# Another interleaving string for the six step lists of a four-layer cross-attention kernel

### What is the reference?

```python
x = _L0(x, ctx)   # q,k,v projections 256->1024, 16 heads of 64, mask, softmax, out projection, + x, layernorm
x = _L1(ctx, ctx, x)  # 16 heads of 16, softmax, out projection, + x, layernorm, FF 256->1024->256, + , layernorm
x = _L2(x, ctx)   # 16 heads of 16, out projection, + x, layernorm
x = _L3(x, ctx)   # layernorm, masked self-attention, +; layernorm, cross-attention, +; layernorm, FF, +
```

### Which lines change?

The string `ORDER` is replaced; the lists, the steps, their operations and the waits are written as before. The number of digits of each kind is the same, so the same steps run, in another alternation; inside each list their order is kept. Which of the three banks a step uses, which `wide` buffer a unit of scores uses, and the counts that the waits compare with all follow from the string. The first eight and the last 18 digits are the same in both strings.

```diff
 ORDER = (
-    "0000012002312022121122122320322201332302220321332032132210323312232132032223231232133303031330433330"
-    "3433415100010000010050000000511110101112210201110212112210221022022222110133031433311304133130350333"
-    "3304101010101101101510000100501000000000011100112101121210212112120110210222022122112330311033033131"
-    "3303103333031411011414510000000000000000055111011101102211201021222102011221202212224011033310131333"
-    "1013331303333351144100100001000000550000011111011011012220101221121200122122022222011013331133033131"
-    "33301330333010101010111111"
+    "0000012021130212221202212302022231033230222323312032122313233102321323320232123123322303031330433330"
+    "3433415011000010000000005000511110110101221120021122112002122210212222041101333101333314033331103333"
+    "0301015101011014101101000010500000000005011110101121101121210012121220120222022221121303130330113330"
+    "3103313333031411011154415000000000000000050110101012212011102221210221110112221204221210133031313330"
+    "1133331303330431514100100010500000000005011110110121012112001222201102222012122212001103133113333101"
+    "33331033333010101010111111"
 )
```

### What did one profiled run look like?

The page is one execution under the profiler, slowest core; times in us unless marked ns, Lnnn a source line. Parts: engine busy times, 40 slices in busy tenths (PEclk is TensorE's granted clock), DMA queues, the critical chain, the costliest instruction groups (busy, mean ns, idle before and its releaser), DMA issues.

```text
span 7749.9 us, 113388 instructions
## 1 busy us (share of the span) xinstructions
PE 6491.7 (84%) x38532; PEld 4507.4 (58%) x38532; DVE 3719.1 (48%) x8554; ACT 3305.1 (43%) x6864; POOL 213.0 (3%) x492
## 2 busy tenths in 40 slices
PE   6888888888888888888888888888888888888888
PEld 4566565665656655566555665556655565555655
DVE  4445544454444544445444454544545445454444
ACT  3344443444444444444444444444444444444444
POOL 0000000000000000000000000000000000000000
PEclk9899998999999999999999999999999999999999
DMA  2111111111111111111111111111111101111011
GB/s 84 41 27 36 38 28 38 27 37 37 31 36 27 40 34 32 34 27 40 34 32 34 27 40 34 32 34 27 40 36 31 36 25 40 35 31 38 23 40 37
DMA packets 321593, 271.58 MB, mean 35 GB/s; under 512 B 70112, under 2 KB 319616, under 8 KB 320928
## 3 DMA queue, kind: packets, MB, share of 16 engines
q1 hardware_dynamic: 320928, 263.27, 13.8%
HBM read 31.04 MB, written 8.39 MB: 5 GB/s over the span
## 4 chain that ended last, share of the span: by engine, by line
PE 68%; DVE 10%; issue 8%; ACT 6%; SPq 4%; POOL 2%; DMA 2%; DVEq 0%; ACTq 0%; POOLq 0%
PE misc L565 29%; PE wide L655 6%; PE acc L590 6%; PE misc L740 5%; PE misc L573 4%; PE misc L685 3%; PE acc L627 3%; SPq L485 3%; PE wide L611 2%; DVE neg_max L991 2%; PE misc L707 2%; ACT probs L816 2%; PE wide L650 2%; PE misc L750 2%; DVE probs L1017 1%
## 5 line engine op out<-in xcount | busy, mean ns | idle before, releaser
L991 DVE TENSOR_REDUCE neg_max<-misc 128x2 f32<-128x512 f32 x2048 | 1294.1, 687 | 469.0 <-PE misc L740 463.5
L740 PE MATMUL misc<-k_st,q_st 128*128 128x512 f32 x2048 | 1032.9, 564 | 299.0 <-ACT k_st L867 70.2
L807 ACT ACTIVATE probs<-wide 128x1024 f32<-128x1024 f32 x768 | 781.5, 1028 | 611.2 <-PE wide L655 400.6
L655 PE MATMUL wide<-q_st,k_st 128*128 128x256 f32 x4096 | 830.6, 330 | 9.5 <-ACT probs L804 4.7
L740 PEld LDWEIGHTS misc<-k_st,q_st 128*128 128x128 f32 x2048 | 437.0, 227 | 583.9 <-issue 200.1
L655 PEld LDWEIGHTS wide<-q_st,k_st 128*128 128x128 f32 x4096 | 664.1, 203 | 146.6 <-issue 74.5
L590 PE MATMUL acc<-probs,v_aug 128*32 128x256 f32 x8192 | 600.6, 391 | 0.3
L573 PE MATMUL misc<-ident,rows 128*128 128x128 f32 x1536 | 266.2, 300 | 264.9 <-DVE rows L1051 125.2
L897 ACT ACTIVATE x_t<-misc,cols 128x256 f32<-128x256 f32 x384 | 195.5, 560 | 670.3 <-PE misc L573 670.3
L816 ACT ACTIVATE probs<-wide,top 128x256 f32<-128x256 f32 x1024 | 470.7, 479 | 24.6 <-DVE top L1007 24.6
L1007 DVE TENSOR_REDUCE top<-wide 128x2 f32<-128x512 f32 x512 | 329.2, 685 | 231.5 <-PE wide L611 230.8
(11 more groups left out here) (124 smaller groups left out, 10685.3 us busy)
## 6 DMA issues: line engine op xcount, KB each, us to landing
k_st<-inner SPq DMA_DIRECT2D x1536, 64.0 KB, 2.0
q_st<-inner SPq DMA_DIRECT2D x1536, 64.0 KB
k_st<-few_rows SPq DMA_DIRECT2D x64, 256.0 KB, 3.9
rows<-in_ctx SPq DMA_DIRECT2D x32, 256.0 KB, 2.8
y_t<-in_x SPq DMA_DIRECT2D x32, 256.0 KB, 3.0
out<-rows SPq DMA_DIRECT2D x32, 256.0 KB, 2.2
q_st<-neg_max_rows SPq DMA_DIRECT2D x256, 8.0 KB
mask<-in_mask SPq DMA_DIRECT2D x33, 64.0 KB, 6.3
```

The source lines that it names most:

```text
L655: ins = mm(wide[w][:, h2, j, :], k_st[s][:, 2 * p + j, keys], q_st[s][:, p, :], start=a != SA and j == 0, stop=True, skip_group_check=True)
L740: ins = mm(misc[b][:, :, :], q_st[s][:, p, qt * P:qt * P + P], k_st[s][:, 2 * p:2 * p + 2, :], start=a != SA, stop=True)
L807: ins = fn(probs[w][:, :, :, :], wide[w][:, :, :, :], ACT.Exp, scale=SCALE[a])
L991: ins = v.tensor_reduce(neg_max[s][:, qt, p:p + 9:8], misc[b][:, :, :], AX_X, ALU.max, negate=True)
```

### How fast was the old version?

| what | value |
|---|---|
| median of 3 runs | 7757.23 us (7740.73 to 7758.37) |
| profiled execution, its own time | 7751.7 us |
| its span | 7749.9 us |
| mean granted TensorE clock | 0.933 |
| TensorE busy | 6491.7 us, 84% |
| VectorE busy | 3719.1 us, 48% |
| ScalarE busy | 3305.1 us, 43% |

### Faster or slower?

Change in run time: -1.6%.

The kernel with the new string takes 7637.34 us (median of 4 runs, 7627.09 to 7655.59) against 7757.8 us for the kernel before (median of 4 runs, 7740.73 to 7762.99): 120 us less, a ratio of 0.9842 with a 95% interval from 0.9824 to 0.9861.

A forecast was written before the change was run, and what follows sets the result against it. TensorE was taken to bound the kernel, with only its idle time movable. A quarter of 438.9 us of waits saved, 110 us, less half given back, left 55 us net: 7757 - 55 = 7702 us, range 7610 to 7785 us.

The forecast's parts named there:

- What bounds the kernel: TensorE bounds the kernel, busy 408 us in a stretch of 485 us, about one turn; this work stays, apart from the clock.
- the idle 77 us a turn: Time in which TensorE stands still, roughly 77 us a turn over 16 turns; only this can move.
- five kinds of waits: TensorE's waits on softmax scaling, layernorm rows (two) and q's movement (two), 438.9 us together; a quarter taken as saved.
- The wait for the softmax's scaled probabilities: Layer 0's softmax, scaled by VectorE before its transposition: 134.8 us of waits, counted within the 438.9 us.
- the layernorm's rows: TensorE's waits for rows from the layernorm: 125.2 and 65.8 us, counted within the 438.9 us.
- the moved q: Waits for the movement of q into its stacked form: 77.5 and 35.6 us, counted within the 438.9 us.
- the first softmax steps and their transpositions: In layer 0, the new string puts XT, V0 and a unit of scores between them, where it had V0 and XT.
- The two shares: A quarter of 438.9 us saved, 110 us; half given back in new waits for banks and VectorE, 55 us net.
- The wait at the loop's seam: Context load, once a turn, 117.7 us in 16 waits: can't be reached, as first eight and last 18 digits stay.
- The way to the other side: One more idle stretch a turn lowers the granted clock: about 80 us, 7837 us; chance of slower by over 0.3%: 0.17.

### Why the prediction had the direction right, and the size and the waits wrong

**The main cause.** Only the order of the steps changed, and with it how long TensorE stands still: 1258 us before and 1143 us after. These 115 us are the measured 120 us, as near as the varying clock lets one say; a second profile of the new order had 1145 us idle, of which some 8 us are missing records. 69 of the 115 us lie in layer 0 and 46 us in the passes behind it. With the new order in layer 0 alone the kernel took 7680 us, 80 us less than before. With the new order behind it alone it took 7750 us, 10 us less.

**What bounds the kernel: right.** The forecast said that TensorE's work would stay and only the idle 77 us a turn could move. The matmuls are the same 38532, and 115 us of idle time went where the time fell by 120 us. For parts of the new order alone the two didn't go together as well, as told below.

**Which waits can be reached: a step that failed.** The forecast took five kinds of waits, 438.9 us in all, and held that a quarter of them would go and half of that come back. Together they are 75.4 + 215.3 + 0 + 46.4 + 102.7 = 439.8 us after: as a group they lost nothing. The wait for the softmax's scaled probabilities fell from 134.8 to 75.4 us, but that for the layernorm's rows went from 191.0 to 215.3 us and that for the moved q from 113.1 to 149.1 us. All other waits were put at nothing, without a reason. Without these five, the context load and a wait of 45 us once at the start, 656 us were idle before and 538 us after: 118 us less. Among them are the max steps' waits for ScalarE's and VectorE's parts of k and q, 47 us before the max steps for which the profile shows no releaser ("issue"), the scores' wait for their buffer (33.2 to 15.2 us) and the product's wait for the transposed probabilities (43.7 to 30.7 us). A wait that moves to another step changes its name in such a list. By step, the idle time before the max steps' matmuls fell from 299.0 to 198.7 us, and that before the transpositions of rows rose from 264.9 to 375.9 us, so behind layer 0 much was moved and 46 us gained.

**Where in layer 0: a step that missed.** The one place that the forecast named is the first softmax steps and their transpositions, which have more steps between them in the new string. The turn's first transposition is there. It didn't wait before, 0.00 us in the mean of 16 turns. What waited was the second unit's product with v (1.77 us a turn), the third unit's transposition (2.65 us), and later a unit of scores (2.07 us).

**The sum: the step that failed.** A quarter of the five kinds of waits was forecast as saved, 110 us, and half of it as given back, 55 us net; 120 us were measured. The two shares were guesses, not readings from rows. In layer 0 alone 69 us of idle time went, and the five kinds as a group gave 0 of the 115 us. That 7637 us still lies between the 7610 and 7785 us that were forecast is owed to the width of that range, and not to the sum.

**The wait at the loop's seam: right.** The first and last digits are the same, and the wait for the context load is 119.5 us where it was 117.7 us.

**The way to the other side: the clock did fall, at a price that didn't repeat.** The forecast's way to a slower kernel was that the granted clock would drop once more in each turn, for about 5 us a turn, 80 us in all. The 5 us are near the 4.0 us by which the same 32 steps, at the start of the fourth layer, took longer in a turn with a clock of 0.81 than in one with 0.94. The clock was 0.922 and 0.924 in two profiles of the new order, and 0.933 before. TensorE's busy time was 19 us more in the one and 14 us less in the other, some 8 of the 14 us being missing records. The clock records of the traces have only two levels, full (2.4 GHz) and half (1.2 GHz), and the stretches with a lowered clock are ones in which TensorE waits: in the 30 us with a clock of 0.72 it was busy for 20.15 us, and in the 485 us with 0.92 for 415.17 us. The Trainium skill's page "TensorE: Matmul & The Clock Gate", Part 1, says that the array's clock takes two levels, that half speed is the default, and that recent activity releases it; the records here, 1.0 and 0.5 and nothing between, agree with the two levels.

**The two parts don't add up in time.** 80 and 10 us alone, 113 to 120 us together. With the passes' new order alone TensorE's idle time behind layer 0 was 47 us less, as with the whole string (46 us), but the granted clock was 0.9185 in the median of its runs against 0.931, and TensorE's busy time 36 us more as read: that took most of it back. By place, the part whose digits were as before took longer in both kernels. With layer 0 alone new, the passes took 5570 us where it was 5554, though TensorE was idle for 23 us less in them. With the passes alone new, the first 101 steps took 2169 us where it was 2147, at the same idle time but for the missing records: the first 28 steps took 43 to 45 us and not 41 us in 12 of 16 turns, and in 8 of 16 before. What grew in both is the busy time for the same matmuls, by about 40 and 22 us. The 16 and 22 us are of the size of what is missing between the sum and the whole, but each is from one profile. Why the clock is lower with these combinations isn't settled, and no run held it fixed, so how much of the 23 to 30 us between the sum and the whole is the clock, and how much the spread of the runs, stays open.

The Trainium skill's page "Perfetto Trace Analysis", section "Optimization Strategy", advises to look for the gaps of the bounding engine, find which instruction's semaphore ends each, and make that dependency start sooner or complete faster. The finding of the gaps is the same here, and the remedy another: ahead of the transposition that waited 2.65 us for its scaled probabilities the new order puts a unit of scores, and 0.95 and 0.18 us of waiting are left.

### What carries over to other kernels?

Where an engine runs many chains in one program order, look at each of its waits by step, not by line: the line's sum says what a wait costs in all, but only the step says which neighbour could fill it. Judge a reordering over a whole stretch, from one place where both orders have done the same steps to the next: two neighbouring steps exchanged moved the time by 8 us, because the filler was missing a few steps later, while the 101 digits around them gave 80 us. Compare idle time between orders, and read the busy time with its granted clock beside it, since the busy time of the same matmuls differed by up to 80 us between these kernels: 6447.6 us at a granted clock of 0.935 and 6527.6 us at 0.917, with as many records missing in both.

### What did the runs show of the hardware?

At another granted clock the same steps take another of a few lengths. With digits 67 to 85 of the new order alone, the 32 steps at the start of the fourth layer took 39.87 us at a clock of 0.94 and 43.91 us at 0.81 in two turns of one execution, with the same instructions and the same work on the other engines, and the whole turns of that kernel took from 473.1 to 484.0 us. Those 32 steps took the short form, under 41 us, in 10 of its 16 turns, and in 1 of 16 before. That is how 62 us were measured where TensorE's idle time fell by about 37 us. As far as these executions show it was luck with the clock, and not a gain that one can build on: with digits 9 to 28 new as well, another 24 us of idle time went, the steps took the long form in all 16 turns, and the time was the same within 4 us (medians of 7694.6 us on one chip and 7698.5 us on another). The Trainium skill's page "TensorE: Matmul & The Clock Gate", Part 1, says that the moments at which the clock is decided don't start anew with the kernel. That would let the same steps meet them differently from turn to turn; no run here set those moments apart from the order of the steps.
